# Twelve attention heads' values with high and low parts in one stationary tile, and two moves of GpSimd work

## What was changed

Values: a head's high parts and low parts stand side by side in the same stationary tile, 64 columns apart, so that one matmul gives both products; the heads are taken in three groups of four, each with its own bank, and the sum of the two halves of the partitions is made by the output projection, whose weights are loaded twice (`wp4`, into the space of `wqkv`). The low part of the probabilities is now multiplied by both parts of the values. The reciprocal sums, their transposes, the scaling and the projection are done three times instead of twice. GpSimd: the clearing of the value tiles, now 3072 columns instead of 6144, stands ahead of the tap matrices; the low parts of the first expert's weights wait for both tiles of the layer norm's result.

```diff
-            sp.dma_start(wp[:, :, :], wp_d).then_inc(ld["wp"], 16)
...
+                if g == 0:
+                    sp.wait_ge(S["qkv_done"], len(QKV_ORDER))
+                    for quad, at in enumerate((0, 64 * 2 * CH, CH)):
+                        src = bass.AP(wp_d.tensor, at, [[0, 2], [2 * CH, 4 * HD0], [1, CH]])
+                        sp.dma_start(wp4[:, quad, :], src).then_inc(ld["wp"], 16)
...
+            pool.memset(parts[:, 0:VP].bitcast(fp32), 0.0).then_inc(S["vpad_zeroed"], 1)
...
-            pool.memset(parts[:, 0:2 * VP].bitcast(fp32), 0.0).then_inc(S["vpad_zeroed"], 1)
...
             def split_first(e):
                 zero_low(e)
+                if e == 0:
+                    pool.wait_ge(S["ln_xn"], TT)
                 split_w1(e)
...
-        def values_of(part, jt, h):
-            at = part * VP + (jt * HEADS0 + h) * 128
+        def values_of(jt, h):
+            at = (jt * HEADS0 + h) * 128
             return parts[:, at:at + 128]
 
-        def value_columns(part, jt, g):
-            at = part * VP + (jt * HEADS0 + g * G0) * 128
-            return parts[:, at:at + GH[g] * (128 + HD0)].rearrange("p (h x) -> p h x", x=128 + HD0)[:, :, 0:HD0]
+        def value_columns(part, jt, middle):
+            quads = range(1, 2) if middle else range(0, 3, 2)
+            at = (jt * HEADS0 + 4 * quads[0]) * 128 + 64 * (part ^ middle)
+            tile = parts[:, :]
+            return bass.AP(tile.tensor, tile.offset + at, [tile.ap[0], [2 * 4 * 128, len(quads)], [128 + HD0, 4], [1, HD0]])
+
+        def value_tokens(jt, middle):
+            tokens = bank[V_BANK][:, jt * CH:(jt + 1) * CH].rearrange("p (g h d) -> p g h d", g=QUADS, d=HD0)
+            return tokens[:, 1:2, :, :] if middle else tokens[:, 0:3:2, :, :]
+
+        def rows_of_high(g):
+            return slice(64, 128) if g == 1 else slice(0, 64)
...
-                g, hh = divmod(h, G0)
-                terms = [(jt, p, v) for p, v in ((0, 0), (0, 1), (1, 0)) for jt in range(TT)]
-                for n, (jt, p, v) in enumerate(terms):
-                    if n == 2 * TT:
+                g = h // 4
+                for part in range(2):
+                    if part:
                         pe.wait_ge(S["pT_done"], h + 1)
-                    last = mm(bank[O0_BANK[g]][:, 0:TOK], values_of(v, jt, h), pT0[:, h % 2, p, jt, :],
-                              start=(hh == 0 and n == 0), stop=(hh == GH[g] - 1 and n == len(terms) - 1))
+                    for jt in range(TT):
+                        last = mm(bank[O0_BANK[g]][:, 0:TOK], values_of(jt, h), pT0[:, h % 2, part, jt, :],
+                                  start=(h % 4 == part == jt == 0), stop=(h % 4 == 3 and part == jt == 1))
                 last.then_inc(S["o_done"], 1)
...
-        oT0, oT1 = late[:, 0:TOK], late[0:64, TOK:2 * TOK]
+        oT = [late[:, at * TOK:(at + 1) * TOK] for at in (0, 1, 4)]
         rrep = late[:, 2 * TOK:3 * TOK].rearrange("p (t c) -> p t c", t=TT)
-        rrow = [late[:, 3 * TOK:4 * TOK], ubuf[0:64, 0:TOK]]
+        rrow = [late[:, 3 * TOK:4 * TOK], late[:, 6 * TOK:7 * TOK], ubuf[:, 0:TOK]]
...
             def reciprocal_sums(g):
-                dve.wait_ge(S["p_done"], TT * (G0, HEADS0)[g])
-                heads = slice(G0 * g, G0 * g + GH[g])
+                dve.wait_ge(S["p_done"], TT * 4 * (g + 1))
+                heads = slice(4 * g, 4 * (g + 1))
                 dve.reciprocal(rrec0[:, :, heads], rsum0[:, :, heads]).then_inc(S["rrec_done"], 1)
                 dve.wait_ge(S["rrec_done"], g + 1)
-                if g == 1:
-                    dve.wait_ge(S["rrow_ps"], 1)
-                dve.tensor_copy(rrep[:, :, 0:GH[g] * HD0].rearrange("p t (h d) -> p t h d", d=HD0),
-                                rrec0[:, :, heads].unsqueeze(3).broadcast_to([128, TT, GH[g], HD0])).then_inc(S["rrep_done"], 1)
+                if g:
+                    dve.wait_ge(S["rrow_ps"], g)
+                for half in range(2):
+                    dve.tensor_copy(rrep[:, :, 64 * half:64 * (half + 1)].rearrange("p t (h d) -> p t h d", h=4),
+                                    rrec0[:, :, heads].unsqueeze(3).broadcast_to([128, TT, 4, HD0])).then_inc(S["rrep_done"], 1)
...
-                dve.wait_ge(S["o_done"], (G0, HEADS0)[g])
+                dve.wait_ge(S["o_done"], 4 * (g + 1))
                 dve.wait_ge(S["rrow_done"], g + 1)
-                dve.tensor_tensor((oT0, oT1)[g][:, :], bank[O0_BANK[g]][0:n, 0:TOK], rrow[g][0:n, :], ALU.mult).then_inc(S["on_done"], 1)
+                dve.tensor_tensor(oT[g], bank[O0_BANK[g]][:, 0:TOK], rrow[g], ALU.mult).then_inc(S["on_done"], 1)
                 dve.wait_ge(S["on_done"], g + 1)
-                dve.tensor_tensor((oT0, oT1)[g][:, :], (oT0, oT1)[g][:, :], (q0, q1v1)[g][0:n, :], ALU.add).then_inc(S["oT_done"], 1)
+                high = rows_of_high(g)
+                queries = q1v1[0:64, :] if g == 2 else q0[high, :]
+                dve.tensor_tensor(oT[g][high, :], oT[g][high, :], queries, ALU.add).then_inc(S["oT_done"], 1)
...
             def project_out(g):
-                pe.wait_ge(ld["wp"], 16)
+                if g == 0:
+                    pe.wait_ge(ld["wp"], 16 * QUADS)
+                    pe.wait_ge(S["nscore_done"], TT * HEADS0)
                 pe.wait_ge(S["oT_done"], g + 1)
                 for it in range(TT):
-                    last = mm(bank[PROJ_BANK[it]][:, 0:CH], (oT0, oT1)[g][:, it * 128:(it + 1) * 128], wp[0:GH[g] * HD0, g, :], start=(g == 0), stop=(g == 1))
-                    if g == 1:
+                    last = mm(bank[PROJ_BANK[it]][:, 0:CH], oT[g][:, it * 128:(it + 1) * 128], wp4[:, g, :], start=(g == 0), stop=(g == QUADS - 1))
+                    if g == QUADS - 1:
...
             values0(HEADS0 - 2)
-            sum_rows(1)
-            values0(HEADS0 - 1)
+            sum_rows(QUADS - 1)
             project_out(0)
             project_out(1)
+            values0(HEADS0 - 1)
+            project_out(2)
```

More of the change, by code:

```diff
@@ L34 @@
 RELTOK = [2 * NREL * n for n in GH]
+QUADS = HEADS0 // 4
 COLS_PER_TILE = 12
@@ L66, in build @@
         xtok = sb("xtok", 128, TT, CH)
-        wqkv = sb("wqkv", KC, NK, 3 * CH)
+        wqkv_tile = sb("wqkv", 128, NK, 3 * CH)
+        wqkv = wqkv_tile[0:KC, :, :]
+        wp4 = wqkv_tile[:, :, :].rearrange("p k c -> p (k c)")[:, 0:QUADS * CH].rearrange("p (g c) -> p g c", g=QUADS)
         cst0, cst1 = sb("cst0", 128, N_CST0), sb("cst1", 128, N_CST1)
@@ L70, in build @@
         relx = [sb("relx0", 128, 2, (2 * IMG - 1) * G0), sb("relx1", 64, 2, (2 * IMG - 1) * (HEADS0 - G0))]
-        wp = sb("wp", 128, 2, CH)
         w1cat = sb("w1cat", KC, NK, 2 * HEADS1 * DK + HEADS1 * DV)
@@ L183, in build @@
         TILE_BANK = [1, 2, 3, 4, 5]
-        SCORE_BANK, PT_BANK, O0_BANK, ROW_BANK = [3, 4, 5], [6, 7], [1, 0], 5
-        PROJ_BANK = [2, 6]
+        SCORE_BANK, PT_BANK, O0_BANK, ROW_BANK = [3, 4, 5], [6, 7], [1, 2, 0], 5
+        PROJ_BANK = [3, 4]
         U_BANK, V_BANK = [6, 0, 7], 2
@@ L448, in high_values @@
                 for jt in range(TT):
-                    for g in range(2):
-                        src = bank[V_BANK][:, jt * CH + 128 * g:jt * CH + 128 * g + GH[g] * HD0].rearrange("p (h d) -> p h d", d=HD0)
-                        act.activation(value_columns(0, jt, g), src, ACT.Copy).then_inc(S["vhi_done"], 1)
+                    for middle in range(2):
+                        act.activation(value_columns(0, jt, middle), value_tokens(jt, middle), ACT.Copy).then_inc(S["vhi_done"], 1)
             def probabilities0(h, it):
@@ L467, in sum_rows @@
             def sum_rows(g):
-                n = GH[g] * HD0
                 act.wait_ge(S["rrow_ps"], g + 1)
-                act.activation(rrow[g][0:n, :], bank[ROW_BANK][0:n, g * TOK:(g + 1) * TOK], ACT.Copy).then_inc(S["rrow_done"], 1)
+                act.activation(rrow[g], halves(ROW_BANK, TOK)[:, g % 2, :], ACT.Copy).then_inc(S["rrow_done"], 1)
             for h in range(HEADS0):
@@ L484, in _ @@
                     high_values()
-                if h == G0 + 2:
-                    sum_rows(0)
+                if h in (6, 10):
+                    sum_rows(h // 4 - 1)
             high_transposed0(HEADS0 - 1)
-            sum_rows(1)
+            sum_rows(QUADS - 1)
             def first_weights(e, a, b, load, done):
@@ L728, in low_values @@
                 for jt in range(TT):
-                    for g in range(2):
-                        src = bank[V_BANK][:, jt * CH + 128 * g:jt * CH + 128 * g + GH[g] * HD0].rearrange("p (h d) -> p h d", d=HD0)
-                        dve.tensor_tensor(value_columns(1, jt, g), src, value_columns(0, jt, g).bitcast(fp32), ALU.subtract).then_inc(S["vlo_done"], 1)
+                    for middle in range(2):
+                        dve.tensor_tensor(value_columns(1, jt, middle), value_tokens(jt, middle), value_columns(0, jt, middle).bitcast(fp32),
+                                          ALU.subtract).then_inc(S["vlo_done"], 1)
```

(48 more changed lines are left out.)

## What the kernel has to compute

```python
x = x + conv_attention(group_norm(x))
t = x.reshape(1, 256, 192)
t = t + relative_attention(layer_norm(t))      # 8 heads, 16 key and 24 value features
t = t + mixture_of_experts(layer_norm(t))      # 8 experts, 768 hidden, the best 2 per token

# conv_attention: 12 heads of 16 features
q, k, v = split(x @ w_qkv.T + b_qkv)
q, k, v = (layer_norm(dwconv3x3(s)) for s in (q, k, v))
attn = softmax((q * 16**-0.5) @ k.T + rel_h[..., None] + rel_w[..., None, :])
o = attn @ v + q
out = o @ w_proj.T + b_proj
```

## Baseline

| | |
|---|---|
| median of 3 runs | 177.89 us (176.4 to 178.7) |
| profiled execution, its own time | 178.92 us |
| span of that execution | 177.1 us |
| TensorE busy | 161.2 us (91%) |
| VectorE busy | 120.8 us (68%) |
| ScalarE busy | 91.7 us (52%) |
| GpSimd busy | 90.2 us (51%) |
| chain that ended last | TensorE 75%, VectorE 10%, DMA 6% |

### One profiled run, no edit

One profiled execution on the slowest core, in us unless ns is written; L12 is line 12 of the kernel. 1 busy time (PEld: TensorE's weight loads), 2 busy tenths in 40 slices (PEclk: granted clock), 3 DMA queues, 4 the chain that ended last, 5 costly groups with the idle time before them and its releaser, 6 DMA issues.

```text
span 177.1 us, 2904 instructions
## 1 busy us (share of the span) xinstructions
PE 161.2 (91%) x1003; PEld 138.7 (78%) x1003; DVE 120.8 (68%) x284; ACT 91.7 (52%) x216; POOL 90.2 (51%) x113
## 2 busy tenths in 40 slices
PE   7699399899999997299999999999799999999993
PEld 5378157468878885078899889799799999999992
DVE  0648959968767786826657764638469967978753
ACT  2125221768677776036579873537536376752600
POOL 4399993747658438703245649200956168380000
PEclk9999969999999999858999999999999999999998
DMA  5970013003810000053000026004446777420001
GB/s 165 282 210 0 2 57 116 29 6 74 291 76 0 4 0 0 0 185 131 2 0 4 2 51 261 0 4 140 182 169 163 222 243 197 140 114 2 4 0 44
DMA packets 6158, 15.81 MB, mean 89 GB/s; under 512 B 1368, under 2 KB 3456, under 8 KB 6144
## 3 DMA queue, kind: packets, MB, share of 16 engines
q1 hardware_dynamic: 5856, 15.17, 27.1%
q10 hardware_dynamic: 288, 0.45, 0.8%
HBM read 14.62 MB, written 0.96 MB: 88 GB/s over the span
## 4 chain that ended last, share of the span: by engine, by line
PE 75%; DVE 10%; DMA 6%; ACT 3%; POOL 2%; issue 1%; SPq 1%; ACTq 0%; DVEq 0%; POOLq 0%
PE bank L1285 15%; PE bank L1309 9%; PE bank L1071 6%; PE bank L983 5%; PE bank L1310 4%; PE bank L1172 4%; PE bank L951 4%; DMA cols<-in_cols 3%; PE bank L1059 3%; PE bank L1044 3%; DVE lnw L777 3%; DVE acc L629 2%; DMA wraw<-in_wexp 2%; PE bank L1141 2%; PE bank L1205 2%; PE bank L1179 2%
## 5 line engine op out<-in xcount | busy, mean ns | idle before, releaser
L333 POOL TENSOR_TENSOR wsplit<-wraw,wsplit 128x768 fp32r<-128x768 f32 (+2 forms) x18 | 35.3, 1980 | 30.4 <-ACT wsplit L406 18.3
L1285 PE MATMUL bank<-xparts,wsplit 128*128 128x256 f32 x240 | 31.0, 285 | 1.0 <-ACT wsplit L406 0.9
L1285 PEld LDWEIGHTS bank<-xparts,wsplit 128*128 128x128 f32 x240 | 29.4, 191 | 1.7 <-ACT wsplit L406 1.2
L1309 PE MATMUL bank<-wsplit,parts 128*128 128x384 f32 x96 | 27.7, 358 | 0.0
L406 ACT ACTIVATE wsplit<-wraw 128x1536 fp32r<-128x1536 f32 (+1 forms) x16 | 20.9, 1325 | 10.4 <-PE bank L1310 7.3
L320 POOL TENSOR_TENSOR attn<-relt 128x256 f32<-128x256 f32 x24 | 18.6, 799 | 12.9 <-DVE nmax L721 9.5
L1310 PE MATMUL bank<-wsplit,parts 128*128 128x192 f32 x96 | 24.0, 250 | 0.0
L582 ACT ACTIVATE parts<-bank 128x512 fp32r<-128x512 f32 x24 | 14.3, 597 | 13.5 <-PE bank L1285 13.4
L1310 PEld LDWEIGHTS bank<-wsplit,parts 128*128 128x128 f32 x96 | 18.3, 191 | 0.0
L1309 PEld LDWEIGHTS bank<-wsplit,parts 128*128 128x128 f32 x96 | 18.1, 188 | 0.0
L923 DVE SCALAR_TENSOR_TENSOR x<-bank,tokw,x 128x192 f32<-128x192 f32 x32 | 13.2, 417 | 7.0 <-PE bank L1310 6.1
(11 more groups left out here) (191 smaller groups left out, 317.4 us busy)
## 6 DMA issues: line engine op xcount, KB each, us to landing
wraw<-in_wexp SPq DMA_DIRECT2D x8, 768.0 KB, 5.0
wraw<-in_wexp SPq DMA_DIRECT2D x8, 576.0 KB, 4.9
cst<-in_cst SPq DMA_DIRECT2D x1, 544.0 KB, 7.8
rel_products<-ubuf SPq DMA_DIRECT2D x2, 248.0 KB, 2.0
wqkv<-in_wqkv SPq DMA_DIRECT2D x1, 432.0 KB, 5.8
cst<-in_cst ACTq DMA_DIRECT2D x1, 376.5 KB, 4.8
w1cat<-in_w1cat SPq DMA_DIRECT2D x1, 336.0 KB, 7.0
wout<-in_wout SPq DMA_DIRECT2D x1, 288.0 KB, 3.0
```

Source lines behind the costliest of these rows:

```text
L333: pool.tensor_tensor(w[:, 1, a:b], wraw[0:p, e % 2, a:b], w[:, 0, a:b].bitcast(fp32), ALU.subtract).then_inc(S[done], 1)
L1285: last = mm(halves(UP_BANK[u % 4], TOK)[:, i, :], wt, x[:, :], start=(n == 0), stop=(n == len(terms) - 1))
L1309: mm(y, h_hi[:, e % 2, hh, t], w[:, :, c], start=(hh == 0), stop=False)
```

## Timing with the edit

Faster: a run takes 4.7% less time than it did.

The kernel became faster: over 20 executions of each the ratio of the times is 0.9528, with a 95% interval of 0.946 to 0.9597. On 177.89 us before that is 169.5 us, 8.4 us less; I had forecast 12.7 us less. The ratio compares the executions in which TensorE's clock was little disturbed, and only 3 of the 20 executions of the changed kernel had a mean granted clock of 1.0 (168.75 to 169.0 us), while 15 had 0.88 to 0.96 (175.67 to 188.42 us), so that its plain median is 176.78 us beside 178.71 us for the kernel before, only 1.9 us less.

What follows compares the result with a forecast made beforehand. The prediction took one chain to set the end, with TensorE running without a gap in the first attention. Savings of 4.0 + 2.7 + 4.0 + 2.0 = 12.7 us off 177.89 gave 165.2 us, range 161.5 to 169.5.

Steps and rivals of the forecast that it cites:

- The clearing off VectorE's tap: Before the first attention: VectorE's first tap of the second image no longer slowed by GpSimd's clearing, about 4.0 us saved.
- The normalisation: After the first attention: its two VectorE operations (4.68 us) no longer run beside GpSimd's weight splits, 4.0 us saved.
- Four value matmuls instead of six: First attention's heads: 0.30 us a head, 3.6 us for twelve; 2.7 us counted after what offsets it.
- The thought of ScalarE and VectorE: First attention: both, busy about 1.6 us a head, would take over some of the bound, reducing the saving.
- The third group: First attention: a third block of sums and projections adds about 0.5 us.
- The set-up of the second attention: Projections after the normalisation (3.75 us) keep the upper clock; splits and addition delay position features; about 2.0 us saved.
- The clock in the rest of the kernel: TensorE's clock expected to stay at its upper level without the idle time; no separate term for the head loop.

## Review

### Why the prediction was wrong, step by step

The main cause of the measured gain is that two GpSimd operations no longer stand beside VectorE operations that sit on the chain. The kernel before with the two moves alone, and six value matmuls a head as ever, took 0.9538 of its old time (0.9458 to 0.9618); the whole change took 0.9528 (0.946 to 0.9597). With the first expert's weight splits no longer waiting for the layer norm, the changed kernel was at 1.0103 (1.0018 to 1.0189); at the same granted clock of 0.94 its profiled execution was 3.7 us longer than with the wait, of which 1.8 us arise at the splits and behind them. Neither move was run alone in the kernel before, and the clearing was put back only at half its size, so the share of each is read from the stretches of the traces. The third part, the merged values, was worth about 1.0 us at most: at a clock of 1.0 the two moves alone took 169.9 us and the whole change 168.75 to 169.0.

- **The clearing off VectorE's tap, forecast -4.0 us: right in mechanism.** VectorE's first tap of the second image fell from 4.37 to 0.67 us, and the products that hang on it began 3.6 us earlier, 0.4 us of that because the constants landed earlier in this execution. What I had not counted: TensorE's 3.16 us of idle time ahead of these products had lowered its clock (0.50 from 24 to 26 us in the kernel before), and without it they took 1.93 us instead of 3.30. The stretch to the first score shrank by 5.3 us. With the halved clearing put back in its old place the kernel stayed about as fast (0.9574, 0.9461 to 0.9687), as only 0.5 us of it was left when the tap began.
- **The normalisation, forecast -4.0 us: right, and exact.** Its two operations took 4.67 us beside the splits and 0.67 us ahead of them; the stretch shrank by 4.0 us. The Trainium skill's page "SBUF — State Buffer", in its section on two separate sides, calls the port pair that GpSimd and VectorE share an exclusive lock that is held for a whole instruction, so that the loser blocks fully. By that rule, the trace agrees: VectorE's operations end 0.14 to 0.15 us after GpSimd's, the tap at 20.61 behind the clearing's 20.46 us, and with the halved clearing at 17.41 behind 17.27.
- **Four value matmuls instead of six, forecast -2.7 us: this is the step that failed.** The forecast was 3.6 us saved, less 0.5 us for the third group of sums and projections and 0.4 us for ScalarE and VectorE taking over the bound. I took 0.61 us for four matmuls from 0.91 for six; they took 0.67. I took 0.30 us a head for twelve heads; only ten value products lie between the first and the last transposes, and where the matmuls alone set the pace a head became 0.23 us shorter. The thought of ScalarE and VectorE was right and its size was wrong: in the changed kernel with the halved clearing put back, where the clock stayed up but for one short fall, heads 7 to 8 took 2.43 us instead of 2.01 and heads 10 to 11 1.61 us instead of 1.16, 1.3 us more than matmuls that are 0.23 us shorter would have given. The third group was the other term: with the first two projections placed ahead of the last value product, the stretch from the last transposes to the last projection grew from 3.57 us to 4.8, about 1.2 us; with the two projections behind the last value product instead, and idle matmuls in both, the loop and the projection took 31.96 us and not 33.01. What came of the 2.7 us is nothing: about 0.5 us more than before in that execution with the low clock taken off (an estimate), and 0.4 us less with TensorE kept busy by idle matmuls in both versions (33.01 against 33.43 us).
- **The set-up of the second attention, forecast -2.0 us: measured -1.4 us.** The clock did stay up there (1.0 from 70 to 80 us, against 0.69 before), and the first projections took 1.97 us instead of 3.75. As forecast, GpSimd's splits, 6.16 us, then stand ahead of its addition and its position features, and this became the whole chain. But the two low parts took 2.93 us where they had taken 2.53, now with VectorE's two beside them, which took 3.33 us where they had taken 1.95.
- **The clock in the rest of the kernel: a term put at nothing, and the reason for the usual time.** The forecast let the clock stay at its upper level once the long wait was gone, and said nothing of the head loop. In the profiled execution it fell at 32 us and at 59 us instead, in the head loop, which took 39.9 us against 31.7. Three of 20 executions kept a clock of 1.0 and took 168.75 to 169.0 us. With eight idle matmuls, four ahead of the loop and two in each of two heads, the profiled loop kept the clock at 1.0 and took 33.0 us, and the four executions lay between 172.16 and 176.07 us, where the changed kernel's 20 lie between 168.75 and 188.42. The fall isn't a matter of fewer value matmuls: the kernel with the two moves alone shows it as well.

The sum at a clock of 1.0: 5.3 + 4.0 + 1.4 = 10.7 us less, and the loop about 0.6 us more (32.3 against 31.73, from the span of 167.0 us), 10.1 us in all, which is 177.1 less 167.0. I forecast 12.7: the first stretch gave 1.3 us more than forecast, the set-up 0.6 us less, and the loop 3.3 us less, as it was to save 2.7. The ratio gives 8.4 us and not 10.1, because the profiled execution of the kernel before, 178.92 us, was 1.0 us above the 177.89 that the ratio is applied to, and because the ratio also counts one execution of 170.91 us. The usual execution gained less still, 1.9 us by the medians, as its clock fell in the head loop.

### What to carry to other kernels

- Before counting instructions saved on the busiest engine, look for an operation that takes several times what its like takes elsewhere in the same trace (4.37 against 0.49 us, 4.67 against 0.67), and see what the neighbour on the shared port does then. Moving such neighbours was worth far more than 24 matmuls fewer.
- When work is regrouped, look at what stands last in the chain: two projections placed ahead of the last product cost 1.05 us, more than half of the 1.74 us that the regrouping had saved up to there.
- When a large wait of TensorE goes away, its clock may fall somewhere else; take more than one execution, with the granted clock beside each, before calling a kernel's time its time.

### What was not expected of the hardware

**One VectorE operation waited through several GpSimd operations.** Two answers on the kernel before, the splits' last two operations from the timeline and the normalisation's from its line (minimum, median and maximum ns, first and last start):

```profile
68.78 4.36 POOL L333 TENSOR_TENSOR wsplit<-wraw,wsplit 64x768 fp32r<-64x768 f32 x2
```

```profile
L777 DVE TENSOR_SCALAR lnw<-x,lmv,lrstd x2: 1046/2374/3702, 69.6 to 73.2; 128x192 f32<-128x192 f32 x2
```

The first of the two split operations ended at about 70.6 us, and the next began at once. The normalisation's first operation, begun at 69.56, did not slip in between: it ended at 73.26, 0.12 us after the last split (73.14). The second took 1.05 us beside the 1.00 us addition that followed. So the two splits counted as one block for the operation that waited beside them. It isn't always so: in the changed kernel GpSimd's two low parts run from 80.35 to 83.28 us and VectorE's two from 80.50 to 83.83, and there VectorE's first ended at 82.17 us, in the middle of GpSimd's second, which took 1.71 us instead of 1.27. These VectorE operations have two tensors as inputs and the normalisation has one; whether that decides was not tested.

**The clock fell without a long wait.** In the changed kernel TensorE's longest wait in the 12 us before the fall at 32 us is 0.69 us; in the kernel before it had been 3.16 us before its first fall, while a wait of 0.68 us at the place of the 0.69 us, at 35.2 us, was followed by no fall. The Trainium skill's page "TensorE: Matmul & The Clock Gate", in its part on the clock gate, says that the gate follows how busy TensorE has been and knows only two rates, one half of the other; in these traces too the granted clock is 1.00 or 0.50 but for the windows in which it changes. Between executions of one kernel its falls differ much: at a mean clock of 1.0 the changed kernel took 168.8 us, at 0.941 about 176.6 us and at 0.88 about 187 us. Why the same program keeps its clock in one execution and not in another stays open.
